# Router logits folded into two earlier matmuls, k turned in one piece, and another split of the PSUM banks

## The edit

The router's weights become eight more columns of w_qkv and of w_o. Since h2 is a row scale times (x1 + attention output @ Wo + bo), its logits are the row scale times the sum of three parts: x1 @ Wr comes with qkv, the attention part comes with the projection through Wo @ Wr, which is computed once at the start, and bo @ Wr is a constant. So h2 is no longer turned and multiplied with w_r. The projection is done in two halves of two token tiles, bo is added to the kept residual rather than to x2, and h2 is computed behind the routing.

The four 128 x 32 tiles of kn are turned as one 128 x 128 tile. ScalarE no longer copies the turned q and k from PSUM; VectorE scales and splits them from there. The eight PSUM banks become three score buffers (six banks), one output bank and one misc bank; before the first sequence and behind the last one the pieces use the score buffers as misc banks too. A unit gets at most one piece that uses a misc bank, and both score blocks of the next unit are issued ahead of the output matmuls of the unit before.

```diff
-assert NU % PROBS == 0 and NS % 2 == 0 and NO % 2 == 0
+SCORES = 3
+FREED = {0: 2, 1: 3}
+assert NU % PROBS == 0 and NO % 2 == 0
...
-BANKLESS = ("norm", "gate", "scatter0", "scatter1", "scatter2", "scatter3")
-
-AT_A = dict(up0=0, up1=1, z=11, x1T=34, qkv01=38, qkv23=39, qT=66, kT=68)
-AT_C = dict(norm=5, gate=20, proj=40, h2T=83, logits=87, rank=96,
+BANKLESS = ("norm", "gate", "keep", "scatter0", "scatter1", "scatter2", "scatter3")
+
+AT_A = dict(up0=0, up1=1, z=11, x1T=34, qkv01=38, qkv23=44, qT=66, kT=68)
+AT_C = dict(norm=5, gate=20, proj01=40, proj23=44, keep=75, rank=90,
             scatter0=98, scatter1=98.5, scatter2=99, scatter3=99.5)
 
 AT_A1 = AT_A | dict(up0=0)
 AT_C0 = AT_C | dict(norm=5)
 
-AT_P1 = dict(qkv01=0, qkv23=1, qT=20, kT=21)
-AT_A0 = dict(up0=25, up1=26, z=34, x1T=50, qkv01=54, qkv23=55, qT=78, kT=80)
+AT_P1 = dict(qkv01=0, qkv23=3, qT=20, kT=21)
+AT_A0 = dict(up0=25, up1=26, z=34, x1T=50, qkv01=54, qkv23=58, qT=78, kT=80)
...
-        while u + 1 < NU and (start[u] < t or sum(n not in BANKLESS for _, n in steps[u]) >= 2
+        while u + 1 < NU and (start[u] < t or sum(n not in BANKLESS for _, n in steps[u]) >= 1
...
+BANKS = 1 + 2 * SCORES
+
+
+def places():
+
+    used, found = [0] * BANKS, {}
+    for kind in ("before", "after"):
+        for piece, j in FILLS[kind].items():
+            bank = 1 + j % (BANKS - 1) if piece not in (("A1", "z"), ("A1", "x1T")) else 0
+            found[kind, piece] = bank, used[bank]
+            used[bank] += 1
+    return found
+
+
+PLACES = places()
+N_FIRST = sum(kind == "before" and bank == 0 for (kind, _), (bank, _) in PLACES.items())
...
+                        sp.dma_start(k_spill[c, p, copy].rearrange("g d (q t) -> q (g d) t", t=P), k_parts[:, p].bitcast(F32)).then_inc(k_spilled[c], 16)
...
-        S2 = [ctx.enter_context(nc.psum_tensor(f"scores{i}", [P, 2, CH], F32)) for i in range(2)]
-        O = [ctx.enter_context(nc.psum_tensor(f"outputs{i}", [P, CH], F32)) for i in range(2)]
-        M = [ctx.enter_context(nc.psum_tensor(f"misc{i}", [P, CH], F32)) for i in range(2)]
-
-        PX, PU, PH, PY = M, [S2[0][:, i, :] for i in range(2)], [S2[1][:, i, :] for i in range(2)], O
+        S3 = [ctx.enter_context(nc.psum_tensor(f"scores{i}", [P, 2, CH], F32)) for i in range(SCORES)]
+        O = ctx.enter_context(nc.psum_tensor("outputs", [P, CH], F32))
+        M = [ctx.enter_context(nc.psum_tensor("misc", [P, CH], F32))] + [S3[i][:, h, :] for i in range(SCORES) for h in range(2)]
+
+        PU, PH, PX = [[S3[n][:, i, :] for i in range(2)] for n in range(SCORES)]
+        PY = [O, M[0]]
...
+                elif name == "keep":
                     pool.wait_ge(h2_ready, cc + 1)
                     hold()
                     tiles = resid[:, bass.ds(b * NT + TQ * c, TQ), :]
...
-                elif name == "qT":
-                    act.wait_ge(parts_ready, cc)
-                    filled_bank(act, L[name])
-                    nc.scalar.activation(q_scaled[:], M[L[name][0]][:], ACT.Copy, scale=qn_col[:]).then_inc(misc_read[L[name][0]], 1)
-                elif name == "kT":
-                    filled_bank(act, L[name])
-                    nc.scalar.activation(k_scaled[:], M[L[name][0]][0:KW, :], ACT.Copy,
-                                         scale=kn_col[:]).then_inc(misc_read[L[name][0]], 1)
...
-                elif name == "h2T":
-                    filled_bank(act, L[name])
-                    nc.scalar.activation(h2T[:], M[L[name][0]][:], ACT.Copy).then_inc(misc_read[L[name][0]], 1)
...
+            v.tensor_scalar(w_qkv[:, W3:], w_qkv[:, W3:], ln2_col[:], None, ALU.mult)
             by_group = lambda ap: ap.rearrange("p (g d) -> p g d", d=HD)
-            v.tensor_tensor(b_vg, b_vg, by_group(O[0][:, KW:2 * KW]), ALU.add)
-            link(v.tensor_copy(w_vg, by_group(O[0][:, 0:KW])))
-            v.tensor_scalar(w_qkv[:], w_qkv[:], ln1_col[:], None, ALU.mult).then_inc(w_scaled, 1)
+            v.tensor_tensor(b_vg, b_vg, by_group(O[:, KW:2 * KW]), ALU.add)
+            link(v.tensor_copy(w_vg, by_group(O[:, 0:KW])))
+            v.tensor_scalar(w_qkv[:, 0:W3], w_qkv[:, 0:W3], ln1_col[:], None, ALU.mult).then_inc(w_scaled, 1)
...
-                    v.tensor_copy(resid[:, bass.ds(b * NT + TQ * c, TQ), :], x1[:]).then_inc(x1_kept, 1)
+                    v.tensor_tensor(resid[:, bass.ds(b * NT + TQ * c, TQ), :], x1[:],
+                                    bo_b[:].unsqueeze(1).to_broadcast([P, TQ, D]), ALU.add).then_inc(x1_kept, 1)
...
-                    q0, w3, m = int(name[3]), W3, M[L[name][0]]
+                    q0, m = int(name[3]), M[L[name][0]]
                     dve.wait_ge(v_kept, cc)
                     filled_bank(dve, L[name])
                     for q in (q0, q0 + 1):
-                        ins = v.scalar_tensor_tensor(qkv[:, q, :], m[:, w3 * (q - q0):w3 * (q - q0) + w3],
-                                                     r1[:, q:q + 1], b_qkv[:], ALU.mult, ALU.add)
-                    ins.then_inc(misc_read[L[name][0]], 1)
+                        v.scalar_tensor_tensor(qkv[:, q, :], m[:, W4 * (q - q0):W4 * (q - q0) + W3],
+                                               r1[:, q:q + 1], b_qkv[:], ALU.mult, ALU.add)
+                    both = m[:, 0:2 * W4].rearrange("p (q w) -> p q w", w=W4)[:, :, W3:]
+                    v.tensor_tensor(lg_x1[:, bass.ds(b * NT + (TQ * c + q0), 2), :], both,
+                                    lg_bo[:].unsqueeze(1).to_broadcast([P, 2, E]), ALU.add).then_inc(misc_read[L[name][0]], 1)
                     if name == "qkv23":
                         rope_and_norm(L, b, c)
-                elif name == "kT":
-
-                    read_bank(dve, L["qT"])
-                    read_bank(dve, L["kT"])
+                elif name in ("qT", "kT"):
+                    x, parts, weight, spilled, count = (M[L[name][0]][:], q_parts, qn_col, q_spilled, Q_SPILL) if name == "qT" \
+                        else (M[L[name][0]][:, 0:P], k_parts, kn_col, k_spilled, K_SPILL)
                     if c:
-                        dve.wait_ge(q_spilled[0], b * Q_SPILL + Q_SPILL)
-                        dve.wait_ge(k_spilled[0], b * K_SPILL + K_SPILL)
+                        dve.wait_ge(spilled[0], b * count + count)
                     else:
-                        dve.wait_ge(q_spilled[NC - 1], b * Q_SPILL)
-                        dve.wait_ge(k_spilled[NC - 1], b * K_SPILL)
-                    both = ((q_scaled, q_parts), (k_scaled, k_parts))
-                    for x, parts in both:
-                        ins = v.tensor_copy(parts[:, 0], x[:])
-                    link(ins)
-                    for x, parts in both:
-                        ins = v.tensor_tensor(parts[:, 1], x[:], parts[:, 0].bitcast(F32), ALU.subtract)
-                    ins.then_inc(parts_ready, 1)
+                        dve.wait_ge(spilled[NC - 1], b * count)
+                    filled_bank(dve, L[name])
+                    link(v.tensor_scalar(parts[:, 0], x, weight[:], None, ALU.mult))
+                    link(v.scalar_tensor_tensor(parts[:, 1], x, weight[:], parts[:, 0].bitcast(F32), ALU.mult, ALU.subtract))
+                    dve.sem_inc(misc_read[L[name][0]], 1)
+                    if name == "kT":
+                        dve.sem_inc(parts_ready, 1)
...
+                elif name in ("proj01", "proj23"):
+                    q0 = int(name[4])
+                    half, tiles = slice(q0, q0 + 2), bass.ds(b * NT + (TQ * c + q0), 2)
+                    both = M[L[name][0]][:, 0:2 * DE].rearrange("p (q w) -> p q w", w=DE)
                     dve.wait_ge(x1_kept, cc + 1)
                     dve.wait_ge(x2_kept, cc)
                     filled_bank(dve, L[name])
-                    v.tensor_tensor(x2[:], M[L[name][0]][:].rearrange("p (q d) -> p q d", d=D), resid[:, tiles, :],
-                                    ALU.add).then_inc(misc_read[L[name][0]], 1)
...
...
+                    v.tensor_tensor(lg[:, half, :], both[:, :, D:], lg_x1[:, tiles, :], ALU.add)
+                    v.tensor_tensor(x2[:, half, :], both[:, :, 0:D], resid[:, tiles, :], ALU.add).then_inc(misc_read[L[name][0]], 1)
+                    if name == "proj23":
+                        route(L, b, c)
...
+            def route(L, b, c):
+                cc = b * NC + c
+                read_bank(dve, L["proj01"])
+                read_bank(dve, L["proj23"])
+                link(v.tensor_tensor(sq[:], x2[:], x2[:], ALU.mult))
+                link(v.tensor_reduce(r2_arg[:], sq[:], AX_X, ALU.add))
+                link(v.tensor_scalar(r2_arg[:], r2_arg[:], 1.0 / D, RMS_EPS, ALU.mult, ALU.add))
+                rsqrt(r2[:], r2_arg[:], r2_tmp[:])
+                link(v.tensor_tensor(lg[:], lg[:], r2[:].unsqueeze(2).to_broadcast([P, TQ, E]), ALU.mult))
+                link(v.tensor_tensor(lg[:], lg[:], br_b[:].unsqueeze(1).to_broadcast([P, TQ, E]), ALU.add))
...
+                ins.then_inc(route_ready, 1)
```

(155 more changed lines are left out.)

36 lines of the change are left out of this document (11 added, 25 removed).

## The program it belongs to

```python
x = layernorm(u + scan(u @ W_in.T) @ W_out.T + u * D)
...
h = rmsnorm(x, ln1_w)
q, k, v = h @ Wq + bq, h @ Wk + bk, h @ Wv + bv
q = rmsnorm(apply_rope(q, cos, sin), qn_w)
k = rmsnorm(apply_rope(k, cos, sin), kn_w)
out = softmax_causal(q @ k.T / sqrt(HD)) @ v
out = out * sigmoid(out @ Wg + bg)
x = x + out @ Wo + bo
h2 = rmsnorm(x, ln2_w)
top1 = argmax(h2 @ Wr + br)
y = expert[top1](h2)
x = layernorm(x_in + x + y)
```

## The kernel as it stood

| what | before |
|---|---|
| time, median of 3 runs | 606.56 us (605.88 to 608.53) |
| the profiled execution, its time | 607.45 us |
| the profiled execution, its span | 605.7 us |
| PE busy | 480.6 us, 79% |
| PEld busy | 237.2 us, 39% |
| DVE busy | 369.8 us, 61% |
| ACT busy | 367.3 us, 61% |
| POOL busy | 187.9 us, 31% |
| chain that ended last, by engine | PE 46%, DVE 11%, ACT 9%, issue 9% |

### Its profile

How to read it: one execution, slowest core, us unless ns; L and a number is a source line. 1 busy time by engine, 2 the same in 40 slices (tenths; PEclk the granted TensorE clock), 3 DMA queues, 4 the chain that set the end, 5 groups by cost and what they waited for, 6 DMA issues and landing times.

```text
span 605.7 us, 11755 instructions
## 1 busy us (share of the span) xinstructions
PE 480.6 (79%) x3328; PEld 237.2 (39%) x3329; DVE 369.8 (61%) x1194; ACT 367.3 (61%) x504; POOL 187.9 (31%) x239
## 2 busy tenths in 40 slices
PE   5443698899989998989999898799995229999970
PEld 2332253244335444434433444234333216655540
DVE  8672755555957966785793887143144535767681
ACT  3402565777967896785798687689982214434330
POOL 3000311111264233236425124523315120243354
PEclk9765887899989999998999999799997559999995
DMA  3012123211032021113103102210103352233311
GB/s 104 18 39 94 43 74 135 68 68 44 28 128 74 36 77 39 60 55 107 65 2 97 42 26 69 102 49 2 36 1 112 131 160 65 79 85 87 92 52 35
DMA packets 25512, 40.57 MB, mean 67 GB/s; under 512 B 3896, under 2 KB 11768, under 8 KB 25472
## 3 DMA queue, kind: packets, MB, share of 16 engines
q1 hardware_dynamic: 21840, 32.17, 16.8%
q0 software_dynamic: 2816, 6.89, 3.2%
q10 hardware_dynamic: 816, 1.03, 0.5%
HBM read 24.47 MB, written 15.57 MB: 66 GB/s over the span
## 4 chain that ended last, share of the span: by engine, by line
PE 46%; DVE 11%; ACT 9%; issue 9%; POOL 3%; DMA 1%; POOLq 0%; ACTq 0%; DVEq 0%; SPq 0%
PE outputs L1243 13%; PE scores L1224 11%; ACT probs L695 7%; PE scores L1290 6%; PE outputs L1305 3%; PE misc L1139 2%; POOL xs_rows L580 2%; PE misc L1155 2%; PE misc L1167 2%; PE misc L1194 1%; PE scores L1291 1%; PE scores L1297 1%; PE misc L1184 1%; POOL probs L608 1%; ACT gate L683 1%
## 5 line engine op out<-in xcount | busy, mean ns | idle before, releaser
L695 ACT ACTIVATE probs<-scores 128x1024 f32<-128x1024 f32 (+1 forms) x320 | 285.8, 940 | 85.7 <-PE scores L1224 83.5
L1243 PE MATMUL outputs<-probs,v_pad 128*32 128x512 f32 (+3 forms) x1536 | 162.4, 512 | 6.7 <-POOL probs L608 6.6
L608 POOL TENSOR_SCALAR_AFFINE_SELECT probs<-probs 128x512 f32<-128x512 f32 x128 | 84.5, 674 | 257.0 <-ACT probs L695 256.8
L1224 PE MATMUL scores<-qT,kT 64*128 64x512 f32 (+3 forms) x768 | 148.4, 428 | 19.6 <-ACT probs L695 11.6
L1224 PEld LDWEIGHTS scores<-qT,kT 64*128 64x128 f32 x768 | 68.3, 190 | 165.3 <-ACT probs L695 109.2
L646 POOL DMA_INDIRECT out<-oT,number_out x40 | 38.8, 969 | 71.7 <-DVE oT L1083 62.5
L1243 PEld LDWEIGHTS outputs<-probs,v_pad 128*32 128x32 f32 x1536 | 34.4, 110 | 47.1 <-issue 26.5
L580 POOL DMA_INDIRECT xs_rows<-routed,slot x32 | 34.6, 1083 | 38.5 <-DVE slot L967 32.4
L1290 PE MATMUL scores<-probs,oT 128*128 x80 | 44.8, 642 | 1.4 <-ACT oT L745 1.0
L831 DVE TENSOR_TENSOR_SCAN stage<-lam,stage 128x512 f32<-128x512 f32 x16 | 21.4, 1373 | 31.4 <-ACT stage L667 28.8
L732 ACT ACTIVATE oT<-scores 128x256 f32<-128x256 f32 x40 | 15.3, 383 | 37.1 <-PE scores L1291 37.1
(11 more groups left out here) (177 smaller groups left out, 641.7 us busy)
## 6 DMA issues: line engine op xcount, KB each, us to landing
qT<-q_spill SPq DMA_DIRECT2D x128, 64.0 KB
stage<-xs_rows SPq DMA_DIRECT2D x42, 130.0 KB, 2.1
q_spill<-q_parts SPq DMA_DIRECT2D x16, 256.0 KB, 2.9
kT<-k_spill SPq DMA_DIRECT2D x64, 64.0 KB
stage<-in_uT SPq DMA_DIRECT2D x8, 256.0 KB, 4.8
k_spill<-k_parts SPq DMA_DIRECT2D x32, 64.0 KB
probs<-in_W SPq DMA_DIRECT2D x1, 2048.0 KB, 10.8
xs_rows<-zero_rows SPq DMA_DIRECT2D x1, 1300.0 KB, 12.2
```

What stands on the lines that cost most here:

```text
L608: nc.gpsimd.affine_select(out=pr, in_=pr, pattern=[[0, GH], [1, P]], compare_op=ALU.is_ge, fill=0.0, base=0, channel_multiplier=-1).then_i ...
L695: nc.scalar.activation(dst, S2[n % 2][:, :, 0:w], ACT.Exp, scale=float(HD) ** -0.5).then_inc(scores_read, 1)
L1224: ins = mm(S2[n % 2][:, m, at:at + w], kT[rows, g, P * i:P * i + P], qT[rows, pair, g, CH * (c + 1) - w:CH * (c + 1)], start=True, stop=Tr ...
L1243: ins = mm(O[unit["out"] % 2][32 * j:32 * j + 32, CH - w:CH], v_pad[:, i, g, :], probs[:, u % PROBS, j, at:at + w], start=unit["first"], s ...
```

## A guess before measuring

The prediction took TensorE to set the pace in attention (busy 74.2 of 80 us). Its terms, about -15 -3 -5 +11, made -12 us and a forecast of 595 us, range 582 to 609.

## On the chip

Change in run time: +10.7%.

The changed kernel takes 672.69 us (671.39 to 673.62, 4 runs) against 606.57 us (605.88 to 608.53): a ratio of 1.1075, 95% interval 1.1049 to 1.1102. It is 66 us slower.

The account below looks back on a forecast made before the run.

Parts of the forecast that it names:

- a single output bank makes TensorE wait behind chains of VectorE: Attention: two or three of eight output turns a sequence meet a long VectorE chain, costing 1 to 3 us each.
- the 11 us in the sum: Attention: the added-wait term, +11 in the sum, for the single output and misc banks, put at 8 to 12 us.
- 5.8 us of norm work ahead of one turn: VectorE's queue: the norm chain from 157.35 to 163.10 us ahead of an output turn, covered before by a second bank.
- the worst case is 618 us: Whole kernel: most of 32 turns exposed 1 us each and misc fills waiting; 35 us back against 23 saved; slower 0.15.
- the single misc bank is part of a small term: Misc bank: its waits, together with the output bank's, cost 8 to 12 us on the whole.
- TensorE sets the pace in attention: Attention: TensorE busy 74.2 of 80 us; work removed there, about 15 us, comes off the end nearly whole.
- kn's turns: TensorE: three of four turns of kn go, about 4.6 of 6.2 us.
- a third score buffer saves 2 to 4 us of waits: Attention: a third score buffer lets TensorE run further behind or ahead, saving 2 to 4 us of its remaining waits.
- the end gets 2 to 3 us shorter: Behind attention: h2's turn, its copy and the logits leave the path to the routing, saving 2 to 3 us.
- The prologue: Before attention: ScalarE's two copies leave the path to the first scores, saving 2 to 3 us.

## Afterwards

### Why the prediction was wrong

The main cause of the 66 us: with one output bank and one misc bank, TensorE has to wait until VectorE, which works through stretches of up to 15.7 us without a gap, comes to the bank. The output bank alone is enough for a loss of that size: the kernel before, with one of its two output banks taken away and nothing else changed, went from 607.8 to 700.1 us, and TensorE waited 81.1 us for VectorE's turn of that bank. In the changed kernel the same wait is 85.4 us.

It isn't the only tie. With the output bank doubled again the changed kernel still took 663.5 us. TensorE then waited 23.0 us for the single misc bank ahead of the turn of k (4.1 us in the changed kernel) and 40.2 us ahead of the turn of q, most of it for rope (14.5 us in the changed kernel). That run also gave up the third score buffer, and the scores kept TensorE busy 157.2 us instead of 125.8. With two misc banks as well it took 630.2 us. With the pieces at their old places too, and up to two of them a unit, the ratio to the kernel before was 0.993 (0.987 to 0.998), and the median of ten executions 610.9 us against 608.2. So the bank split and the plan that came with it made the loss, and the folded logits, the single turn of k and the split from PSUM didn't.

Point by point:

- **That a single output bank makes TensorE wait behind chains of VectorE** was the right mechanism, and the step that failed is the size of that term, the 11 us in the sum. The prediction took two or three of eight turns in a sequence at 1 to 3 us each, and 8 to 12 us for output and misc bank together. By its own factors 8 to 12 turns in four sequences make 8 to 36 us, so the sum stood at the low end. Measured were 15 waits with 85.4 us, on average 5.7 and at most 13.5 us: more the length than the number. The prediction counted 5.8 us of norm work ahead of one turn as the chain. Rope stands directly in front of it: together 15.0 us in the kernel before, and rope and routing 15.7 us after. A second bank gives VectorE a whole key head, three or seven units, to be late by. With it the kernel before shows no wait for the turn, so its list of waits couldn't tell how much of that slack was in use.
- **That the worst case is 618 us** used the same mistake, 1 us a turn.
- **That the single misc bank is part of a small term** failed too: giving it back, with two output banks in place, was worth 33 us (663.5 to 630.2).
- **That TensorE sets the pace in attention, so that what is taken from it comes off the end nearly whole, 15 us**, failed too. The busy time was read rightly, 74.2 of 80 us, but with banks and plan as before the work alone came to a ratio of 0.993, about 4 us (606.6 x 0.0073), and by the medians to no gain. Of kn's turns 3.3 us went instead of 4.6. Where the rest went wasn't settled; TensorE's waits for probs from GpSimd were 6.6 us in the kernel before and 9.8 to 16.2 us in every run with the moved work, but no run tests them. In the changed kernel TensorE was busy 54.8 of 80 us, and the pace had gone to the handovers to VectorE.
- **That a third score buffer saves 2 to 4 us of waits**: TensorE's waits for ScalarE's exponentials ahead of the scores fell from 11.6 to 2.5 us, and the scores kept it busy 125.8 us instead of 148.4, which the prediction didn't have. What this alone is worth in time no run shows.
- **That the end gets 2 to 3 us shorter** was about right: from the last turn to the end 139.3 us against 143.5. The prologue gained nothing: the first output matmul comes at 61.4 us against 61.0.

Here idle time cost TensorE its clock as well. In the kernel before with one output bank the granted clock is 0.843 on average instead of 0.898, and the same instructions keep TensorE busy 504.0 us instead of 480.6, so 23.4 of the 92.9 us of longer span are slower matmuls and 69.5 us idle time. The stretches around the 13.3 us wait in the changed kernel (length, busy us and count of PE, PEld, DVE, ACT and POOL, then the granted clock, DMA share and GB/s):

```profile
150.00:164.00 14.00, 14.00 (x104) 5.83 (x102) 4.54 (x12) 10.08 (x12) 4.32 (x7) 0.91 0.12 42
...
165.00:178.00 13.00, 0.00 (x0) 0.00 (x0) 11.63 (x45) 2.02 (x3) 0.00 (x0) 0.68 0.02 8
178.00:180.00 2.00, 1.87 (x9) 0.20 (x9) 0.08 (x1) 0.00 (x0) 0.00 (x0) 0.50 0.03 8
180.00:183.00 3.00, 3.00 (x16) 1.41 (x16) 1.50 (x2) 1.06 (x2) 0.00 (x0) 0.50 0.00 0
183.00:190.00 7.00, 7.00 (x61) 2.63 (x55) 1.26 (x4) 5.73 (x8) 3.01 (x4) 0.98 0.32 94
```

After a stretch with no matmul (165 to 178 us) the clock is granted at 0.50, the lower of its two levels (1.2 of 2.4 GHz), for the next 5 us, and eight output matmuls that took 1.06 us at 158.57 take 1.93 us at 178.13. The Trainium skill's page "TensorE: Matmul & The Clock Gate" names this in "What's actually happening": the array falls to half its clock when it has been idle. This trace agrees, 0.50 behind the wait and 0.98 from 183 us on.

VectorE comes to the turn only behind everything ahead of it in its queue. The Trainium skill's page "PSUM — Partial Sum Buffer" says in "Engine vs sequencer instructions" that VectorE's queue is strictly first in, first out. The trace agrees: the turn of 0.71 us starts at 177.37, within 0.1 us of the start of the last instruction of a 15.7 us stretch. When ScalarE emptied the bank instead, the waits for it were at most 0.9 us.

### What to carry to other kernels

Before a PSUM bank is taken from a handover, ask how late its reader may come with one bank and with two, and lay that beside the longest unbroken stretch in the reader's queue (here up to 15.7 us against units of about 2 us). Here the second buffer hid such a stretch completely, so its waits couldn't be found in the profile of the kernel that had it; the reader's timeline ahead of each handover shows the stretch. When two engines are tied in several places, freeing one tie can move the wait to the next: when the changed kernel got its second output bank back, 85.4 us of waits went and TensorE's idle time fell by 34.5 us. And a bank given back in one place is taken from another: the same run gave up a score buffer, its scores kept TensorE busy 31.4 us longer, and 9 us of time came back.

### What was not expected of the hardware

With three score buffers both score blocks of a unit are issued in one go, and four matmuls of 512 columns then take 0.74 us (in the changed kernel at 164.10 us, granted clock 1.00 from 162 to 165 us), where two by themselves take 0.50 us in the kernel before (at 155.29 us, granted clock 1.00 from 154 to 156 us). Whether the third buffer or the order of issue does it, no run separates. Over the kernel the scores keep TensorE busy 125.8 us instead of 148.4, and 125.3 and 128.7 us in the runs in which ScalarE empties the bank and in which the plan is as before, against 157.2 us with two score buffers and the output bank doubled. By the profile that is more than the folded logits and the turns of h2 took away (9.3 and 5.7 us), and TensorE is busy least, 469.2 and 468.9 us, in two kernels with three score buffers that take 672.7 and 648.4 us.
